# Unpacking 4-bit codes on VectorE: mask and shift with an immediate in place of a second tensor

## The chip, the cores and the metric

The kernel runs on one core of a Trainium2 chip. The metric is device time in microseconds (us) of one launch; the time of a version is the median over its runs. Besides that one execution is profiled, and all rows of a trace below come from it.

## What is computed

One transformer layer over 1024 tokens of width 256, one batch, in float32 at input and output. Cut to what matters:

```python
x = x + layernorm(attention(layernorm(x)))     # 16 heads, causal, low-rank q and kv, rope
x = x + layernorm(ffn(layernorm(x)))

def dequant(W_packed, scales):                 # W_packed: int32, two 4-bit codes in each number
    low, high = W_packed & 15, W_packed >> 4 & 15
    vals = NVFP4_LUT[stack([low, high])]       # 0 .5 1 1.5 2 3 4 6 and their negatives
    return vals * scales                       # one scale for each block of 32

def ffn(x):                                    # Wg, Wu: 2048 x 256; Wd: 256 x 2048
    gate, up = x @ Wg.T, x @ Wu.T
    return (gelu(gate) * up) @ Wd.T
```

## The kernel before

**Engines and order.** Every engine has its own program, and the order in each is written out by hand. The middle of the kernel is a loop over `NQ` quads (a group of 4 heads, one block of 128 keys, up to 512 queries) with four steps each, one for each head; a step is numbered `t`. At each step PE (TensorE) does the score matmuls of one head, three matmuls of float16 parts (L1003, L1005, L1007), behind a shift matmul (L1186), and after a quad the product with the values (L1221). Tables of step numbers (`JOB_STEPS`, `UNIT_STEPS`, `WJOB_STEPS`, `SPREAD_STEPS`, `DEQUANT_STEPS` and others) say at which step other work is put in between. None of them is touched.

**What goes in between.** A *unit* is a matmul of queries and keys whose row maximum is wanted (PE L1152, with a mask matmul L1158 at the diagonal); VectorE (DVE) reduces it from PSUM (`maxima`, L1546). The units, the projections and the weight transposes share three PSUM banks in turn, so PE can start one only when DVE (or ScalarE, ACT) has emptied the bank used three turns before (`aux_free`).

**The weights.** The packed codes come in 12 chunks `q` of 128x512 int32. SyncE loads chunk `q` into one of two buffers of `RAW`. DVE unpacks it in place in `spread(q, part)`: part 0 at step `SPREAD_STEPS[q]`, part 1 a step later. Four instructions of 128x512 int32 turn the codes into the bits of two float16 numbers:

1. L1618: `y = (y << 12) | y`, two tensor inputs (both are `y`)
2. L1622: `t = (y & 0x00070007) << 9` into `BITS`
3. L1625: `y = (y & 0x00080008) << 12` in place
4. L1627: `y = t | y`, and chunk `q` is ready (`s_bits`)

`link` makes each of the first three wait for its own end before the next instruction of DVE. The shift distances 9 and 12 stand in a small tensor `SHIFT` [128, 2], filled by two memsets (L1421) at the start; `by(i)` reads one column of it broadcast to 512 elements, as second tensor input of `scalar_tensor_tensor`.

GpSimd (POOL) then multiplies chunk `q` with its scales (`dequant`, L646, 128x1024, at step `DEQUANT_STEPS[q]`), behind the causal cuts of the probabilities (`cut`, L677) in its queue. PE transposes the product (`wjob`, L1103, two of them for each chunk), ACT copies the high float16 part out (`whi`, L861, L865) and DVE the low part (`wlo`, L1637, L1641). The tail of the attention (projection L1268, norms L1648 to L1681) starts at step `STEP0`, beside the last chunks. When all 24 weight jobs are done, a loop of 32 steps does the feed-forward part (L1351 to L1365), almost all of it on PE.

Of the kernel before, what the change touches and what calls it, by code (L numbers as in the profile page):

```python
# [11 lines left out]
I32 = mybir.dt.int32  # L12
ALU = mybir.AluOpType
# [24 lines left out]
def layer_kernel(nc, x, w_dkv, w_dq, w_kr, w_qc, w_qr, w_uk, w_uv, w_o, gate_w, gate_s, up_w, up_s,  # L38
                 down_w, down_s, rope_cos, rope_sin, out):
    with ExitStack() as ctx:  # L40
        def sb(name, shape, dt=F32):
            return ctx.enter_context(nc.sbuf_tensor(name, shape, dt))
# [21 lines left out]
        WO = sb("WO", [128, 2, E])  # L64
        RAW = sb("RAW", [128, 2, 512], I32)
        BITS = sb("BITS", [128, 512], I32)
        SHIFT = sb("SHIFT", [128, 2], I32)
        DQ = sb("DQ", [128, 2, 1024])
        ident = sb("ident", [128, 128])
        identb = sb("identb", [128, 128], BF16)  # L70
# [162 lines left out]
        def bank(b, w=512):  # L233
            return PS[:, b, 0:w]
# [1155 lines left out]
        def _(dve):  # L1390
            chain = [0]

            def link(ins):

                chain[0] += 1
                ins.then_inc(s_v, 1)
                dve.wait_ge(s_v, chain[0])

            V_ = nc.vector

            def row_stats(k):
                dve.wait_ge(ld_x[k], 16)
                for b in range(XPARTS[k].start, XPARTS[k].stop):
                    i = V_.bn_stats(st6[:, b, :], X[:, b, :])
                link(i)
# [11 lines left out]
                    V_.tensor_scalar(XN[:, b, :], X[:, b, :], mv[:, b, 0:1], rs[:, b:b + 1],  # L1417
                                     ALU.subtract, ALU.mult).then_inc(s_xn, 1)

            for i in range(2):  # L1420
                link(V_.memset(SHIFT[:, i:i + 1], (9, 12)[i]))  # L1421
            row_stats(0)
            row_factors(0)
            row_stats(1)
# [182 lines left out]
                link(V_.tensor_scalar(tmp2, tmp1, gx[:, 10:11], IS * FS, ALU.mult, ALU.mult))  # L1607
                V_.tensor_scalar(CEPS, tmp2, tmp2, EPS, ALU.mult, ALU.mult).then_inc(s_sf, 1)

            def by(i):  # L1610
                return SHIFT[:, i:i + 1].broadcast_to([128, 512])

            def spread(q, part):

                y, t = CODES[q % 2], BITS[:, :]
                if part == 0:
                    dve.wait_ge(ld_raw[q % 2], 16 * (q // 2 + 1))
                    link(V_.scalar_tensor_tensor(out=y, in0=y, scalar=12, in1=y,  # L1618
                                                 op0=ALU.logical_shift_left, op1=ALU.bitwise_or))
                    if q >= 1:  # L1620
                        dve.wait_ge(s_bits, q)
                    link(V_.scalar_tensor_tensor(out=t, in0=y, scalar=0x00070007, in1=by(0),  # L1622
                                                 op0=ALU.bitwise_and, op1=ALU.logical_shift_left))
                else:
                    link(V_.scalar_tensor_tensor(out=y, in0=y, scalar=0x00080008, in1=by(1),  # L1625
                                                 op0=ALU.bitwise_and, op1=ALU.logical_shift_left))
                    V_.tensor_tensor(y, t, y, ALU.bitwise_or).then_inc(s_bits, 1)  # L1627

            def wlo(j):
# [23 lines left out]
            def mlp_out(b):  # L1653
                return PS[:, 4 + b // 2, 256 * (b % 2):256 * (b % 2) + 256]
# [74 lines left out]
            for k in range(NQ):  # L1729
                for s in range(4):  # L1730
                    t = 4 * k + s
                    for j in STEP_JOBS[t]:
                        if j[0] in "RS":
                            turn(*j)
                        if j[0] == "N":
                            nope_low(j[1])
                    for u in at(UNIT_STEPS, t, UNITS_UPTO[0]):
                        maxima(u)
                        if u + 1 in UNITS_UPTO:
                            shift_values(UNITS_UPTO.index(u + 1))  # L1740
                    for j in at(WJOB_STEPS, t):
                        wlo(j)
                    if t >= STEP0:
                        tail(t - STEP0)
                    if t == SCALE_STEPS[0]:
                        scale_maxima()
                    if t == SCALE_STEPS[1]:
                        scale_rows()
                    if t == SCALE_STEPS[2]:
                        scale_factors()  # L1750
                    for part in range(2):
                        for q in at(SPREAD_STEPS, t - part):
                            spread(q, part)

            for k in range(2 * NT):
# [3 lines left out]
                                        in1=bank(k % 2), op0=ALU.add, op1=ALU.mult)\  # L1759
# [3 lines left out]
                                        in1=bank(k % 2), op0=ALU.add, op1=ALU.mult)\  # L1763
# [3 lines left out]
                if k >= 2:  # L1767
                    dve.wait_ge(m_lo, k - 1)
                V_.scalar_tensor_tensor(out=itr[:, k % 2, :], in0=hg[:, k % 2, :],
                                        scalar=KI[:, n:n + 1], in1=bank(2 + k % 2), op0=ALU.mult,  # L1770
                                        op1=ALU.mult).then_inc(m_it, 1)
# [5 lines left out]
            for b in (6, 7):  # L1777
                i = V_.bn_stats(st6[:, b, :], mlp_out(b))
            link(i)
            for b in range(HALF, NB):  # L1780
                i = V_.bn_aggr(mv[:, b, :], st6[:, b, :])
# [4 lines left out]
                                    in1=rs[:, 4:8], op0=ALU.mult, op1=ALU.mult).then_inc(e_nm, 1)  # L1786
# [45 lines left out]
```

## Time and profile before

| | us |
|---|---|
| median of 3 runs | 440.04 |
| lowest and highest | 438.58, 440.17 |
| the profiled execution: its own time | 439.75 |
| its span in the trace | 437.7 |
| PE busy | 405.3 |
| VectorE (DVE) busy | 309.0 |
| ScalarE (ACT) busy | 226.9 |
| GpSimd (POOL) busy | 175.7 |

The span begins with the first instruction and ends with the last; 2.05 us of the execution's own time lie around it. The busy time of PE counts a matmul to its modelled end, and matmuls overlap, so a PE that is busy is not always one that is at its peak: where a stall matters, starts are compared. A row of a timeline gives start, duration, engine, line and operation, and in brackets the idle time before it and what ended it. The clock of PE that the chip granted is full from the first few us on, but for the end.

### The profile page before, as it was taken

What the parts mean: (1) busy time and instruction counts of PE and PEld (TensorE: products, weight loads), DVE (VectorE), ACT (ScalarE), POOL (GpSimd) and SP (SyncE); (2) the same over time, 40 slices, a digit from 0 to 9 for tenths busy, and PEclk for the clock granted to TensorE, in tenths of its full rate; (3) what the DMA queues carried; (4) which work ended last, traced back from release to release, by engine and by line L of the source; (5) the groups of instructions that cost most, each with busy time, mean ns of one, the idle gap of its engine ahead of it and who ended that gap; (6) DMA issues with size and microseconds to landing.
All of it is one profiled execution on the core that took longest, in us unless ns stands there. A gap on an engine that the chain in (4) does not pass through costs nothing.

```text
span 437.7 us, 7484 instructions
## 1 busy us (share of the span) xinstructions
PE 405.3 (93%) x2691; PEld 209.2 (48%) x2691; DVE 309.0 (71%) x593; ACT 226.9 (52%) x350; POOL 175.7 (40%) x212
## 2 busy tenths in 40 slices
PE   2898789999899999999999799999999999999992
PEld 1434335434354344454444354554666566655661
DVE  5488697648995379754889979765776765577654
ACT  2564374764356654568445365565345445544451
POOL 3343253543343643435434354461334433344433
PEclk9989899999999999999999999999999999999998
DMA  9956454455004660036611010000000000000001
GB/s 216 214 105 144 113 141 95 101 134 127 24 1 103 156 151 0 1 79 161 172 24 50 25 49 24 2 1 0 2 0 2 0 2 0 1 12 25 12 1 48
DMA packets 37251, 27.61 MB, mean 63 GB/s; under 512 B 16224, under 2 KB 31328, under 8 KB 37216
## 3 DMA queue, kind: packets, MB, share of 16 engines
q1 hardware_dynamic: 32256, 25.57, 24.3%
q10 hardware_dynamic: 4960, 1.57, 1.8%
q8 instruction: 22, 0.36, 0.4%
q14 instruction: 13, 0.11, 0.1%
HBM read 8.26 MB, written 1.05 MB: 21 GB/s over the span
## 4 chain that ended last, share of the span: by engine, by line
PE 68%; DVE 21%; DMA 3%; issue 3%; ACT 3%; POOL 1%; ACTq 0%; DVEq 0%; POOLq 0%
PE PS L1003 14%; PE PS L1007 13%; PE PS L1005 13%; DVE MXB L1546 10%; PE PS L1358 9%; PE PS L1221 5%; PE PS L1152 4%; DMA WGT<-in_L_attn_W_qr_dram 3%; DVE RAW L1618 2%; PE PS L1186 2%; DVE RAW L1627 2%; DVE RAW L1625 2%; DVE BITS L1622 1%; PE PS L1103 1%; PE PS L1268 1%
## 5 line engine op out<-in xcount | busy, mean ns | idle before, releaser
L874 ACT ACTIVATE PT<-PS,nrm 128x1024 f32<-128x1024 f32 (+3 forms) x96 | 85.8, 901 | 73.8 <-PE PS L1007 73.5
L1546 DVE TENSOR_REDUCE MXB<-PS 128x1 f32<-128x512 f32 (+3 forms) x152 | 90.7, 653 | 11.5 <-PE PS L1158 8.4
L723 POOL TENSOR_TENSOR QQ<-PT,QQ 128x512 f16<-128x512 f32 x32 | 37.1, 1160 | 85.2 <-ACT QQ L983 85.2
L1003 PE MATMUL PS<-QQ,KK 128*128 128x512 f16 (+3 forms) x192 | 62.3, 328 | 1.3 <-issue 1.3
L1007 PE MATMUL PS<-QQ,KK 128*128 128x512 f16 (+3 forms) x192 | 61.8, 326 | 0.0
L1005 PE MATMUL PS<-QQ,KK 128*128 128x512 f16 (+3 forms) x192 | 61.8, 326 | 0.0
L1152 PE MATMUL PS<-KK,QQ 128*128 128x512 f16 (+3 forms) x192 | 51.3, 327 | 8.0 <-DVE MXB L1546 5.1
L969 ACT ACTIVATE PT<-PS,SM 128x512 f32<-128x512 f32 x32 | 22.0, 688 | 59.1 <-PE PS L1007 59.1
L677 POOL TENSOR_SCALAR_AFFINE_SELECT PT<-PT 128x256 f32<-128x256 f32 x64 | 28.2, 449 | 56.1 <-ACT PT L874 56.1
L1358 PE MATMUL PS<-WP,QQ 128*128 128x256 f16 x384 | 47.2, 273 | 0.7 <-ACT QQ L983 0.5
L1358 PEld LDWEIGHTS PS<-WP,QQ 128*128 128x128 f16 x384 | 37.4, 98 | 12.0 <-ACT QQ L983 0.8
L1221 PE MATMUL PS<-PT,V 128*17 128x512 f32 (+3 forms) x384 | 40.1, 491 | 0.1
L1762 DVE SCALAR_TENSOR_TENSOR PT<-PT,PS 128x512 f32<-128x512 f32 x32 | 22.0, 688 | 25.4 <-ACT PT L976 25.4
L1758 DVE SCALAR_TENSOR_TENSOR PT<-PT,PS 128x512 f32<-128x512 f32 x32 | 22.0, 687 | 18.6 <-ACT PT L969 18.0
L611 POOL TENSOR_TENSOR KST<-STG,KST 128x512 f16<-128x512 f32 x16 | 19.0, 1188 | 36.9 <-ACT STG L825 36.8
L646 POOL TENSOR_TENSOR DQ<-RAW,SG 128x1024 f32<-128x1024 f16 x12 | 23.0, 1914 | 24.2 <-DVE RAW L1627 21.1
L1152 PEld LDWEIGHTS PS<-KK,QQ 128*128 128x128 f16 x192 | 17.5, 97 | 29.7 <-DVE MXB L1546 15.4
L630 POOL TENSOR_TENSOR WP<-STG,WP 128x512 f16<-128x512 f32 x16 | 18.9, 1186 | 23.4 <-ACT WP L846 23.4
L1003 PEld LDWEIGHTS PS<-QQ,KK 128*128 128x128 f16 x192 | 18.7, 97 | 18.6 <-issue 8.1
L976 ACT ACTIVATE PT<-PT,SM 128x512 f32<-128x512 f32 x32 | 23.1, 721 | 6.5 <-DVE PT L1758 6.5
L1007 PEld LDWEIGHTS PS<-QQ,KK 128*128 128x128 f16 x192 | 18.8, 98 | 13.8
L1511 DVE TENSOR_TENSOR STG<-PS,CA 128x512 f32<-128x512 f32 x16 | 11.0, 690 | 20.0 <-PE PS L1007 17.8
(200 smaller groups left out, 771.4 us busy)
## 6 DMA issues: line engine op xcount, KB each, us to landing
KK<-KST SPq DMA_DIRECT2D x28, 128.0 KB, 2.3
STG<-STG SPq DMA_DIRECT2D x48, 64.0 KB, 2.0
QQ<-QN SPq DMA_DIRECT2D x24, 128.0 KB, 2.3
QQ<-WP SPq DMA_DIRECT2D x24, 128.0 KB, 2.3
KK<-KR SPq DMA_DIRECT2D x8, 256.0 KB, 4.3
QQ<-QN SPq DMA_DIRECT2D x16, 64.0 KB, 2.0
QQ<-WP SPq DMA_DIRECT2D x16, 64.0 KB, 2.0
RAW<-L_ffn_gate_W_packed_dram SPq DMA_DIRECT2D x4, 256.0 KB, 3.3
```

Of the source, the lines that this page charges most:

```text
L646: nc.gpsimd.tensor_tensor(DQ[:, q % 2, :].rearrange("p (b k) -> p b k", k=QB), codes, sc.unsqueeze(2).broadcast_to([128, 32, QB]), ALU.mul ...
L677: nc.gpsimd.affine_select(out=o, in_=o, compare_op=ALU.is_ge, fill=0.0, base=0, pattern=[[0, 2], [1, 128]], channel_multiplier=-1).then_in ...
L723: nc.gpsimd.tensor_tensor(IH[:, k % 3, 1, :], itr[:, k % 2, :], IH[:, k % 3, 0, :], ALU.subtract).then_inc(m_lo, 1)
L874: nc.scalar.activation(PT[:, k % 2, 2 * p:2 * p + 2, 0:w], PS[:, 2 * p:2 * p + 2, 0:w], ACT.Exp, scale=ESC).then_inc(s_ex, 1)
L976: nc.scalar.activation(inn[:, k % 2, :], inn[:, k % 2, :], ACT.Tanh, scale=KT[:, n:n + 1]).then_inc(m_th, 1)
L1003: nc.tensor.matmul(out_, lhs[0], rhs[0], start=start, stop=False, skip_group_check=not check)
L1005: nc.tensor.matmul(out_, lhs[0], rhs[1], start=False, stop=False, skip_group_check=not check)
L1007: return nc.tensor.matmul(out_, lhs[1], rhs[0], start=False, stop=stop, skip_group_check=not check)
L1152: mm = nc.tensor.matmul(PS[:, b, w * i:w * i + w], QQ[:, n % 3, h0 + i, 0, 128 * s:128 * s + 128], KK[:, g % 2, h0 + i, 0, k0:k1], start=( ...
L1221: mm = nc.tensor.matmul(PS[32 * h:32 * h + DH + 1, 4, start(k):512], V[:, b, HG * g + h, :], PT[:, k % 2, h, 0:512 - start(k)], start=(b = ...
L1358: mm = nc.tensor.matmul(o, lh, WD[i % 2][:, n, :], start=(n == 0 and i == 0 and a % 2 == 0), stop=(n == NT - 1 and i == 2), skip_group_che ...
L1546: V_.tensor_reduce(MXB[:, n % 2, part, s, h0:h0 + nh], bank(aux_bank("unit", u), nh * (k1 - k0)).rearrange("p (h t) -> p h t", h=nh), AX.X ...
```

## The change

The two instructions of `spread` that mask and shift take the shift distance as a second immediate, in the form with one tensor input and two constants (`tensor_scalar`), in place of the form with a scalar and two tensor inputs. `SHIFT`, its two memsets and `by` go. No instruction is moved on any engine, and all tables stay.

```diff
-        SHIFT = sb("SHIFT", [128, 2], I32)
...
-            for i in range(2):
-                link(V_.memset(SHIFT[:, i:i + 1], (9, 12)[i]))
...
-            def by(i):
-                return SHIFT[:, i:i + 1].broadcast_to([128, 512])
-
             def spread(q, part):
...
-                    link(V_.scalar_tensor_tensor(out=t, in0=y, scalar=0x00070007, in1=by(0),
-                                                 op0=ALU.bitwise_and, op1=ALU.logical_shift_left))
+                    link(V_.tensor_scalar(t, y, 0x00070007, 9, ALU.bitwise_and,
+                                          ALU.logical_shift_left))
                 else:
-                    link(V_.scalar_tensor_tensor(out=y, in0=y, scalar=0x00080008, in1=by(1),
-                                                 op0=ALU.bitwise_and, op1=ALU.logical_shift_left))
+                    link(V_.tensor_scalar(y, y, 0x00080008, 12, ALU.bitwise_and,
+                                          ALU.logical_shift_left))
                     V_.tensor_tensor(y, t, y, ALU.bitwise_or).then_inc(s_bits, 1)
```

## Rows read from the trace of the kernel before

**Rows 1.** The page: busy time by engine, and the chain that ended last by engine
```profile
PE 405.3 (93%) x2691; PEld 209.2 (48%) x2691; DVE 309.0 (71%) x593; ACT 226.9 (52%) x350; POOL 175.7 (40%) x212
...
PE 68%; DVE 21%; DMA 3%; issue 3%; ACT 3%; POOL 1%; ACTq 0%; DVEq 0%; POOLq 0%
```

**Rows 2.** One line's instructions: duration ns min/median/max, first and last start us, forms
```profile
L1618 DVE SCALAR_TENSOR_TENSOR RAW<-RAW x12: 677/868/1997, 105.6 to 271.3; 128x512 int32<-128x512 int32 x12
...
L1622 DVE SCALAR_TENSOR_TENSOR BITS<-RAW,SHIFT x12: 691/692/776, 106.6 to 272.6; 128x512 int32<-128x512 int32 x12
...
L1625 DVE SCALAR_TENSOR_TENSOR RAW<-RAW,SHIFT x12: 679/690/924, 108.3 to 274.0; 128x512 int32<-128x512 int32 x12
...
L1627 DVE TENSOR_TENSOR RAW<-BITS,RAW x12: 691/692/775, 109.1 to 274.7; 128x512 int32<-128x512 int32 x12
```

**Rows 3.** Groups of DVE by line and form: busy us, mean ns of one | idle before
```profile
L1673 DVE TENSOR_SCALAR CA<-PS,mv,rs 128x256 f32<-128x256 f32 x8 | 4.3, 537 | 0.0
...
L1701 DVE TENSOR_TENSOR STG<-PS,rc 128x256 f32<-128x256 f32 x8 | 3.4, 424 | 0.3
...
L1681 DVE TENSOR_SCALAR STG<-X,mv,rs 128x256 f32<-128x256 f32 x8 | 3.2, 404 | 0.0
...
L1602 DVE TENSOR_SCALAR SM<-SM 128x16 f32<-128x16 f32 x1 | 1.2, 1198 | 0.0
```

**Rows 4.** Timeline of PE behind chunk 0: start, us, line, [idle before <-releaser]
```profile
110.42 0.40 PE L1168 MATMUL PS<-identb,NM 128*128 128x128 bf16 x4 [0.20 <-DVE MXB L1546]
...
111.61 0.99 PE L1152 MATMUL PS<-KK,QQ 128*128 128x512 f16 x3 [0.21 <-DVE MXB L1546]
112.81 0.39 PE L1152 MATMUL PS<-KK,QQ 128*128 128x512 f16 x1 [0.21 <-DVE MXB L1546]
```

**Rows 5.** Timeline of DVE behind chunk 1
```profile
126.64 1.29 DVE L1546 TENSOR_REDUCE MXB<-PS 128x1 f32<-128x512 f32 x2 [0.23 <-PE PS L1158]
```

**Rows 6.** Timeline of PE beside and behind chunks 2 and 3
```profile
166.27 0.33 PE L1007 MATMUL PS<-QQ,KK 128*128 128x384 f16 x1
166.72 0.39 PE L1152 MATMUL PS<-KK,QQ 128*128 128x512 f16 x1
...
178.46 0.34 PE L1152 MATMUL PS<-KK,QQ 128*128 128x384 f16 x1 [0.20 <-DVE MXB L1546]
```

**Rows 7.** Timeline of PE beside chunks 4 to 7
```profile
228.11 0.60 PE L1152 MATMUL PS<-KK,QQ 128*128 128x512 f16 x2 [0.21 <-DVE MXB L1546]
...
235.47 0.34 PE L1152 MATMUL PS<-KK,QQ 128*128 128x384 f16 x1 [0.20 <-DVE MXB L1546]
...
242.37 0.39 PE L1152 MATMUL PS<-KK,QQ 128*128 128x512 f16 x1 [0.79 <-DVE KK L1637]
...
245.35 0.27 PE L1007 MATMUL PS<-QQ,KK 128*128 128x256 f16 x1
247.55 0.39 PE L1152 MATMUL PS<-KK,QQ 128*128 128x512 f16 x1 [1.93 <-DVE MXB L1546]
247.77 0.22 PE L1158 MATMUL PS<-maskb,identb 128*128 128x128 bf16 x1
```

**Rows 8.** Timeline of DVE beside chunks 4, 6 and 7
```profile
224.24 1.29 DVE L1546 TENSOR_REDUCE MXB<-PS 128x1 f32<-128x512 f32 x2 [0.20 <-PE PS L1152]
...
237.32 1.53 DVE L1618 SCALAR_TENSOR_TENSOR RAW<-RAW 128x512 int32<-128x512 int32 x1
...
242.83 1.93 DVE L1618 SCALAR_TENSOR_TENSOR RAW<-RAW 128x512 int32<-128x512 int32 x1
```

**Rows 9.** Timeline of POOL beside chunks 6 and 7
```profile
236.40 1.92 POOL L646 TENSOR_TENSOR DQ<-RAW,SG 128x1024 f32<-128x1024 f16 x1
...
241.93 0.41 POOL L677 TENSOR_SCALAR_AFFINE_SELECT PT<-PT 128x256 f32<-128x256 f32 x1 [2.81 <-ACT PT L874]
242.31 1.91 POOL L646 TENSOR_TENSOR DQ<-RAW,SG 128x1024 f32<-128x1024 f16 x1
```

**Rows 10.** Timeline of PE behind chunk 11
```profile
275.88 1.13 PE L1268 MATMUL PS<-WO,STG 128*128 128x256 f32 x4 [0.21 <-DVE CA L1673]
```

## The prediction

> **What bounds the kernel now.** I read the page first. PE is busy for 405.3 of 437.7 us, but the chain of waits that ended last lies only for 68% on PE and for 21% on DVE [rows 1]: there are stretches in which PE waits for a PSUM bank that DVE has still to empty. The 12 chunks of codes are unpacked in such stretches, so the second view was the four lines of `spread` [rows 2]. Each undisturbed instruction takes 691 ns; only L1618, the first of each four, is often longer, up to 1997 ns. The third view is the timeline of PE around each chunk, and here one has to count with care: a saving on DVE gives back no more than the time that PE stands still behind it. That time is small at most chunks and large at 241 to 248 us [rows 7].
>
> How a stall is counted: a matmul of 512 columns lets the next one start 0.22 us later (247.55 to 247.77), and one of 256 columns half of that, 0.11. From 245.35 the next start was due at 245.46 and came at 247.55, so PE lost 2.09 us, where the bracket says 1.93 [rows 7]. A bracket is thus some 0.16 short, since it counts from the modelled end, and I add 0.16 to each bracket of a PE row.
>
> **The price of the new form.** 24 instructions (12 at L1622, 12 at L1625) change form. No `tensor_scalar` of this size or of int32 is in the trace, so it is bounded. The upper bound is no gain, 691 ns, the present duration at one element per step. The lower one comes from float32 rows [rows 3]. From PSUM, 256 elements take 424 ns with tensors alone (L1701) and 537 ns as `tensor_scalar` with two per-partition scalars (L1673): two such scalars cost 113 ns. L1681 is the same instruction with its tensor in SBUF and takes 404 ns, so without the scalars 291 ns, 133 less than 424. The element rate at one per step is (691 - 424) / 256 = 1.04 ns, 267 ns for 256 elements; 133 is half of it. One tensor in SBUF therefore runs at two elements per step. With the fixed part 424 - 267 = 157 ns, 512 elements take 157 + 267 = 424 ns. I take this end: the row it rests on has the same operation, both tensors in SBUF, and no scalars to fetch in the new form. So each saves 691 - 424 = 267 ns, and 24 of them 6.4 us of DVE. That is also the largest gain that I allow for.
>
> [...]
>
> **Removed at the start.** Two memsets go, in front of a wait for the input. DVE has idle time there, so I cost them at nothing; without this cover they would bring a gain of the size of the two memsets, far below one of the terms here.
>
> **What comes back, chunk by chunk.** A chunk saves 0.53 us on DVE.
> - *Chunk 0.* PE then stalls at 110.42, 111.61 and 112.81, each for 0.36 or 0.37 us [rows 4]. All are ended by the reduction L1546 in a DVE that runs without a break. The sum of 1.1 is more than the 0.53 saved, so all of it comes back: **0.53**.
> - *Chunk 1.* No stall of PE follows before DVE itself idles and waits for PE (0.23 us at 126.64 and as much again at the next pair) [rows 5]. DVE is only idle for longer: **0**. The work that hides it is PE's own; were PE faster here, at most 0.53 would show.
> - *Chunks 2 and 3.* 1.07 us are saved on DVE, but PE stalls only for 0.29 at 166.72 (166.27 plus 0.16 for 384 columns) and for 0.36 at 178.46 [rows 6]. The first lies behind one saved instruction, 0.27; the second is taken whole: 0.27 + 0.36 = **0.63**.
> - *Chunks 4 and 5.* Behind the first saved instruction of chunk 4 DVE waits for PE, 0.20 us at 224.24 [rows 8], so that one is lost. The second is worth 0.27 at the stall of 0.37 at 228.11. With 0.53 more from chunk 5, the stall of 0.36 at 235.47 goes too [rows 7]. PE is 0.27 + 0.36 = **0.63** earlier, and DVE 0.80.
> - *Chunks 6 and 7.* Here a third engine comes in. L1618 of chunk 6 starts at 237.32 and takes 1.53 us, while POOL's L646 runs from 236.40 to 238.32; L1618 of chunk 7 starts at 242.83 and takes 1.93, beside an L646 from 242.31 to 244.22 [rows 8, 9]. Both end some 0.54 us after L646: DVE is held by POOL when both want SBUF. Those L646 start behind a cut (L677) whose probabilities come from ACT and PE (the bracket of 241.93), so they come earlier only by PE's 0.63. DVE's 0.80 is cut to 0.63 at chunk 6. Two instructions later it is 0.63 + 0.53 = 1.16, and the stall at 242.37 (0.95) gives PE another 0.53. At chunk 7 DVE is cut to 0.63 once more and gains 0.53 again, so that the stall of 2.09 at 247.55 ends 1.16 us earlier, by as much as PE is earlier already, and stays as long as it was. Together **0.53**.
> - *Chunks 8 to 11.* The weight jobs follow ACT's copies and PE here, and the only stall behind these chunks that DVE ends is that of 0.37 at 275.88 [rows 10]. The 1.07 us of chunks 10 and 11 cover it: **0.37**.
>
> Sum: 0.53 + 0 + 0.63 + 0.63 + 0.53 + 0.37 = 2.69 us. From 439.75, the profiled execution's own time, that gives 437.06. That execution is 0.29 below the median of 440.04, so against the median it is 437.35; I write **437.2**, between the two. What is late next are the same banks: PE still stalls for about 2.1 us at 247, where L1618 stands behind L646.
>
> **The rivals.**
> 1. *The race for SBUF is won.* With the shifts above, L1618 of chunk 7 comes to 242.83 - 1.16 = 241.67, and POOL's L646 to 242.31 - 0.63 = 241.68: a tie. If DVE is first, its 1.93 us become 0.69, and PE's stall at 247.55 has room for these 1.24 us. The time is then 436.0. For it speaks that a waiting DVE is served before POOL's next instruction, since L1618 ended soon after one L646. Against it: POOL's queue is full there, a cut directly ahead of L646 [rows 9].
> 2. *Most is spent elsewhere.* The stalls of 0.36 us are each near the size of one saving, and shifting them can open others (a wait for the exponentials, for instance). If only chunk 0 and the large stall at 242.37 pay, the gain is about 1.1 and the time 438.8.
> 3. *The change does not do what it says.* int32 with masks and shifts stays at one element per step, 691 ns. Nothing is gained: 440.0. For it: every doubled row is float32 [rows 3].
> 4. *Slower: the one-tensor form waits for POOL.* L1602 is a `tensor_scalar` of 16 elements with constants and took 1198 ns [rows 3], about 1.0 us of it wait, while L1622 and L1625 are rarely disturbed today (medians 692 and 690, [rows 2]). If each of the 24 met such a wait, DVE would lose 24 x (1.0 - 0.27) = 17.5 us. The share that reaches PE is 2.69 / 6.4 = 0.42, so 7.3 us: 447. It decides from a mean added wait of 0.27 us on; slower by 2.2 us takes 0.49. Against it: L1618, with two tensors, waits as well, so the form before is held by the same rule.
>
> The Trainium skill ("SBUF — State Buffer", "SBUF: two separate sides") says that a two-port VectorE instruction holds the pair shared with GpSimd against every GpSimd instruction, and a two-tensor one only against those that read SBUF. This speaks for rival 4; but POOL's long instructions here all read SBUF [rows 9], so the number of conflicts would hardly change.
>
> **How the numbers follow.** Forecast 0.46, race won 0.16, mostly spent elsewhere 0.19, no doubling 0.13, slower 0.06. The range from 434.8 to 439.8 takes in the first three with 1.2 us below the second, and reaches into the fourth as far as runs of one kernel spread (438.58 to 440.17); left out are a part of the fourth, the fifth, and a gain of over 5 us. What a measurement here can tell from no change is about 0.5%, 2.2 us, so 437.8 is the border. The forecast lies only 0.6 below it: of its 0.46 I give 0.42 to faster and 0.04 to the same; with the race won and 0.02 of the third, faster has 0.60. The same has 0.04 + 0.17 + 0.13 = 0.34, slower 0.06.
>
> **What the profile of the changed kernel would show.** L1622 and L1625 at about 424 ns each would show the price right, at 691 wrong. The stalls of PE behind chunks 0, 2 and 3 should be gone, and the wait at chunk 1 be longer on DVE. L1618 of chunk 7 at about 0.7 us means that the race was won; at 1.9 or more the cut held. If medians of the two lines rise above 700 ns, rival 4 is at work. The prediction is wrong if PE comes to the feed-forward loop less than 1 or more than 5 us earlier than before.

## The result and the profile after

| | before | the change |
|---|---|---|
| median, us | 439.64 (9 runs) | 437.07 (9 runs) |
| lowest and highest | 438.07, 440.17 | 434.85, 439.46 |
| ratio, 95% interval | | 0.9931 [0.9907, 0.9955] |
| the profiled execution | 439.75, span 437.7 | 439.46, span 437.5 |

The change is faster by 0.7%, some 3.0 us by the ratio and 2.6 by the medians. The profiled execution happens to be the slowest of its nine, with a mean granted clock of 0.977 where the one of before had 0.988. Its span says nearly nothing about the change (0.2 us less); its rows, taken stretch by stretch, say a lot. The clock does not make the gain of the medians: over its nine runs the change has a mean of 0.988, and the 87 runs of the kernel before in the experiments below have 0.986 to 0.987. A difference of 0.001 is some 0.4 us of 437 by an estimate, of the 2.6 to 3.0.

The page: busy time by engine, and the chain that ended last.
```profile
PE 405.9 (93%) x2691; PEld 210.5 (48%) x2691; DVE 303.4 (69%) x591; ACT 227.0 (52%) x350; POOL 174.8 (40%) x212
...
PE 79%; DVE 11%; DMA 3%; issue 3%; ACT 3%; POOL 1%; ACTq 0%; DVEq 0%; POOLq 0%
```
DVE is busy for 5.6 us less, and its share of the chain fell from 21% to 11% [rows 1].

The unpacking by line (duration ns min/median/max); L1612, L1616, L1619 are L1618, L1622, L1625 of before.
```profile
L1612 DVE SCALAR_TENSOR_TENSOR RAW<-RAW x12: 677/817/2057, 106.1 to 271.2; 128x512 int32<-128x512 int32 x12
...
L1616 DVE TENSOR_SCALAR BITS<-RAW x12: 426/427/679, 107.1 to 272.1; 128x512 int32<-128x512 int32 x12
...
L1619 DVE TENSOR_SCALAR RAW<-RAW x12: 416/426/670, 108.7 to 273.4; 128x512 int32<-128x512 int32 x12
```
692 and 690 ns became 427 and 426 [rows 2]. That fits two elements per step for int32 as well, and the 424 worked out from float32 rows was right.

PE at the places of [rows 4, 6, 7].
```profile
110.59 0.39 PE L1167 MATMUL PS<-identb,NM 128*128 128x128 bf16 x4
...
111.66 0.99 PE L1151 MATMUL PS<-KK,QQ 128*128 128x512 f16 x3 [0.21 <-DVE MXB L1543]
112.86 0.39 PE L1151 MATMUL PS<-KK,QQ 128*128 128x512 f16 x1 [0.21 <-DVE MXB L1543]
...
166.15 0.33 PE L1006 MATMUL PS<-QQ,KK 128*128 128x384 f16 x1
166.34 0.39 PE L1151 MATMUL PS<-KK,QQ 128*128 128x512 f16 x1
...
177.90 0.34 PE L1151 MATMUL PS<-KK,QQ 128*128 128x384 f16 x1
...
241.20 0.39 PE L1151 MATMUL PS<-KK,QQ 128*128 128x512 f16 x1 [0.67 <-DVE KK L1631]
...
244.17 0.27 PE L1006 MATMUL PS<-QQ,KK 128*128 128x256 f16 x1
246.14 0.39 PE L1151 MATMUL PS<-KK,QQ 128*128 128x512 f16 x1 [1.69 <-DVE MXB L1543]
```
The brackets at the shift transpose (110.59) and at 177.90 are gone, and the gap at 166 shrank from 0.29 to 0.03. The long stall is still there: from 244.28 to 246.14, 1.86 us.

To read the gain off two traces, take the same matmul in both and subtract its starts. I took the difference at the edges of each chunk's stretch (times of before):

| stretch, chunks | start less before: from, to | gained | forecast |
|---|---|---|---|
| 108 to 114, chunk 0 | +0.53, +0.05 | 0.48 | 0.53 |
| 114 to 160, chunk 1 | +0.05, +0.03 | 0.02 | 0 |
| 160 to 182, chunks 2, 3 | +0.03, -0.53 | 0.56 | 0.63 |
| 220 to 236, chunks 4, 5 | -0.46, -1.05 | 0.59 | 0.63 |
| 236 to 247.6, chunks 6, 7 | -1.05, -1.41 | 0.36 | 0.53 |
| 247.6 to 251.5 | -1.41, +0.26 | -1.67 | not foreseen |
| 262 to 277, chunks 8 to 11 | +0.26, -0.22 | 0.48 | 0.37 |

The places of the chunks gave 2.49 us together, against 2.69 in the forecast. The table starts with +0.53, which has nothing to do with the chunks. At 24 us the execution of the change was 1.15 us earlier than the other, and between 44 and 52 us it lost 1.67 us: a wait of PE at 45 us was 0.6 us longer, and its clock was at 0.71 and 0.50 in the windows of 44 to 48 and 48 to 52 us, where the one of before had 1.00 and 0.57. So the clock of the kernel before is not full all the way from the first us to the end, as the text ahead of the prediction has it; it also had 0.60 in 20 to 24 us. The lead of 1.15 us at the start is not the two memsets either: experiments that kept them reach 24 us by 1.3 to 2.6 us earlier than the kernel before, and ones without them anywhere from 3.1 us earlier to 1.1 later.

The row with -1.67 is the clock. By windows of 4 us in the trace of the change (busy us of PE, PEld, DVE, ACT, POOL, then PEclk):
```profile
244.00:248.00 4.00, 2.15 (x16) 1.14 (x13) 3.93 (x8) 0.17 (x1) 0.15 (x1) 0.89 0.20 70
248.00:252.00 4.00, 4.00 (x33) 2.41 (x31) 2.70 (x6) 1.20 (x2) 0.41 (x1) 0.69 0.00 0
```
and before, at the same work:
```profile
245.00:249.00 4.00, 1.92 (x17) 0.93 (x14) 3.93 (x7) 0.05 (x1) 0.76 (x1) 1.00 0.22 70
249.00:253.00 4.00, 4.00 (x48) 2.91 (x46) 3.28 (x8) 2.25 (x4) 0.77 (x2) 1.00 0.00 0
```
Behind the long stall the granted clock was at 1.2 GHz for a part of the stretch (mean 0.69), where before it stayed at 2.4 GHz (1.00), although PE had stood still for longer there. The matmuls of 256 columns that follow one another by 0.11 us before (249.08, 249.19, 249.30) do so by 0.21 here. So the stall can, but need not, be followed by the lower level, and one execution of each cannot tell how often. The runs can, as far as means go: the nine of the change have spans of 432.9 to 433.8 us where the mean clock was 0.989 or more (four runs), and of 435.0 to 437.5 where it was 0.977 to 0.985 (five). This spread of 4.6 us is larger than the gain, so two single runs say nothing about it.

### The profile page after: what moved, and what is told of

It reads as the page before. It is cut to its first block, busy times and chain, and to the rows that moved or that the text cites. A ratio compares the mean times of both kernels' runs of the same rounds, so it can differ in the third digit from the quotient of the medians.

```text
span 437.5 us, 7481 instructions
## 1 busy us (share of the span) xinstructions
PE 405.9 (93%) x2691; PEld 210.5 (48%) x2691; DVE 303.4 (69%) x591; ACT 227.0 (52%) x350; POOL 174.8 (40%) x212
## 3 DMA queue, kind: packets, MB, share of 16 engines
HBM read 8.26 MB, written 1.05 MB: 21 GB/s over the span
## 4 chain that ended last, share of the span: by engine, by line
PE 79%; DVE 11%; DMA 3%; issue 3%; ACT 3%; POOL 1%; ACTq 0%; DVEq 0%; POOLq 0%
PE PS L1002 16%; PE PS L1006 14%; PE PS L1004 14%; PE PS L1357 9%; PE PS L1220 7%; PE PS L1151 6%; DVE MXB L1543 5%; PE PS L1185 3%; DMA WGT<-in_L_attn_W_qr_dram 3%; PE PS L1102 1%; PE PS L1267 1%; PE PS L1157 1%; PE PS L1034 1%; ACT PT L873 1%; DVE RAW L1612 1%
## 5 line engine op out<-in xcount | busy, mean ns | idle before, releaser
L1002 PE MATMUL PS<-QQ,KK 128*128 128x512 f16 (+3 forms) x192 | 62.8, 331 | 1.9 <-issue 1.9
L1006 PE MATMUL PS<-QQ,KK 128*128 128x512 f16 (+3 forms) x192 | 62.5, 329 | 0.0
L1004 PE MATMUL PS<-QQ,KK 128*128 128x512 f16 (+3 forms) x192 | 62.5, 329 | 0.0
L676 POOL TENSOR_SCALAR_AFFINE_SELECT PT<-PT 128x256 f32<-128x256 f32 x64 | 27.1, 432 | 56.8 <-ACT PT L873 56.7
L645 POOL TENSOR_TENSOR DQ<-RAW,SG 128x1024 f32<-128x1024 f16 x12 | 23.0, 1915 | 24.1 <-DVE RAW L1621 20.2
```

What stands on the lines that cost most here:

```text
L645: nc.gpsimd.tensor_tensor(DQ[:, q % 2, :].rearrange("p (b k) -> p b k", k=QB), codes, sc.unsqueeze(2).broadcast_to([128, 32, QB]), ALU.mul ...
L676: nc.gpsimd.affine_select(out=o, in_=o, compare_op=ALU.is_ge, fill=0.0, base=0, pattern=[[0, 2], [1, 128]], channel_multiplier=-1).then_in ...
L1002: nc.tensor.matmul(out_, lhs[0], rhs[0], start=start, stop=False, skip_group_check=not check)
L1004: nc.tensor.matmul(out_, lhs[0], rhs[1], start=False, stop=False, skip_group_check=not check)
L1006: return nc.tensor.matmul(out_, lhs[1], rhs[0], start=False, stop=stop, skip_group_check=not check)
```

## The experiments

**The time on DVE, or the form itself?** Behind each of the 24 instructions DVE does a reduction that nobody reads.
```diff
+            def pad(i):
+                dve.wait_ge(s_vs, 1)
+                dve.wait_ge(s_const, 12)
+                V_.tensor_reduce(SM[:, 7, i % NT:i % NT + 1],
+                                 V[:, 0, :, :].rearrange("p h c -> p (h c)")[:, 0:185], AX.X,
+                                 ALU.max)
```


> The one-tensor form stays, and behind each of the 24 instructions DVE gets a reduction of 185 elements (one input, which takes about the 267 ns that were saved). Theory (what counts is the time on DVE): the gain is gone, ratio to the kernel before 1.000 within 0.003, some 439.6 us, and PE stands still behind chunks 0, 2 and 3 as it did before. Rival (it is the form itself, one tensor in place of two, that frees SBUF for POOL, or the clock): the ratio stays near 0.993.

Measured: 438.93 us, 0.9988 [0.9966, 1.0009], no difference from the kernel before. The two lines in question by form (busy us, mean ns), with the padding:
```profile
L1610 DVE TENSOR_REDUCE SM<-V 128x1 f32<-128x185 f32 x24 | 8.3, 346 | 0.8
...
L1623 DVE TENSOR_SCALAR BITS<-RAW 128x512 int32<-128x512 int32 x12 | 5.3, 441 | 0.4
L1627 DVE TENSOR_SCALAR RAW<-RAW 128x512 int32<-128x512 int32 x12 | 5.2, 433 | 0.0
```
The new form is there and as short as in the change, and the gain is gone within the interval. The 0.993 of the rival lies outside the interval. It is the time on DVE that counts. The match is not exact: from 105 to 300 us PE still gains 0.84 us on the trace of before, in small steps at most of the chunks. Why is open: an instruction with its padding delays the next one by 0.73 us (230.61 to 231.34) where the old form took 0.72 (244.80 to 245.52), so the padding has the right size.

**One half of the chunks.** New form for chunks 0 to 3 alone.
```diff
+                    if q < 4:
+                        link(V_.tensor_scalar(t, y, 0x00070007, 9, ALU.bitwise_and,
+                                              ALU.logical_shift_left))
+                    else:
+                        link(V_.scalar_tensor_tensor(out=t, in0=y, scalar=0x00070007, in1=by(0),
...
```


> Only chunks 0 to 3 use the new form, chunks 4 to 11 the old one. Theory (a stall gives back at each chunk what its size allows): PE is 1.0 to 1.2 us earlier from 180 us on against a trace with the same clock before, ratio 0.9975. Rival (all of the gain comes from the long stall near 247 us): PE is no earlier beyond 250 us, ratio 1.000.

Measured: 439.26 us, 0.9985 [0.996, 1.0011]. The interval holds both expectations. The trace tells them apart: the start of the same matmul less that of before goes from -0.11 at 108 us to -0.58 behind chunk 0 and -1.07 behind chunk 3, then stays (-0.95 at 236). So these chunks give 0.47 and 0.57 us by themselves, as in the change (0.48 and 0.56), and chunks 4 to 7 nothing with the old form. At 247 to 251 this trace too lost 1.4 us, at a mean clock of 0.58 in 246 to 250.

**No unpacking at all**, for what is left to be had. The kernel leaves out the four instructions and builds its weights from the raw codes.
```diff
                 if part == 0:
                     dve.wait_ge(ld_raw[q % 2], 16 * (q // 2 + 1))
...
+                    V_.memset(BITS[:, q:q + 1], 0).then_inc(s_bits, 1)
```


> This kernel leaves out the unpacking: the four instructions of each chunk are replaced by one memset of a single column, so the weights are built from raw codes. Theory (PE is held by DVE only at the banks behind the chunks): the stalls of PE at 110 to 113, 166, 178 and 228 to 248 us vanish, some 6.5 us together, so 433 us, ratio 0.985. Rival (DVE bounds the whole middle part): most of the 27 us of DVE come back, under 425 us.

Measured: 433.78 us, 0.9866 [0.9834, 0.9899]. Between 220 and 252 us, by windows, this kernel and then the one before:
```profile
220.00:252.00 32.00, 30.76 (x263) 15.92 (x262) 20.70 (x41) 17.22 (x26) 14.36 (x21) 1.00 0.13 37
```
```profile
220.00:252.00 32.00, 28.01 (x227) 13.30 (x226) 30.64 (x47) 13.87 (x19) 12.12 (x16) 1.00 0.12 34
```
10 us less of DVE make only some 2.8 us more of PE's time busy here; by the starts of the same matmuls PE gains 4.0 us in this stretch. Over the whole kernel all of the unpacking is worth 5.9 us, as the theory had it (433 us), and not the 38.6 that its four lines take on DVE in the kernel before. The change got about half of the possible with 5.6 of these 38.6.

**DVE's backlog, or the place of chunk 7?** Chunks 4 and 5 go to where DVE is idle for a good part, around 190 to 210 us; their loads are issued earlier too.
```diff
-        SPREAD_STEPS = [39, 51, 83, 93, 132, 139, 146, 148, 157, 163, 167, 170]
-        DEQUANT_STEPS = [40, 52, 88, 101, 132, 145, 149, 154, 159, 162, 163, 173]
+        SPREAD_STEPS = [39, 51, 83, 93, 107, 111, 146, 148, 157, 163, 167, 170]
+        DEQUANT_STEPS = [40, 52, 88, 101, 116, 120, 149, 154, 159, 162, 163, 173]
```


> New form, and chunks 4 and 5 are loaded, unpacked and scaled some 20 steps earlier (steps 107 and 111 in place of 132 and 139), where DVE is a third busy. Theory (DVE's backlog between 222 and 248 us causes the long stall near 246): the backlog is 5 us smaller there, the stalls at 227, 241 and 246 shrink by 2 to 3 us together, ratio 0.987, 434 us. Rival (the stall near 246 is set by POOL's L646 and the first instruction of chunk 7, whatever DVE's backlog): no more than 0.5 us against the change, ratio 0.992.

Measured: 437.75 us, 0.9951 [0.9928, 0.9974]: my theory (0.987) fell. The rival's 0.992 lies just outside the interval too, on the better side, but the stall does what it said. PE's long stall, and DVE and POOL ahead of it:
```profile
242.45 0.27 PE L1005 MATMUL PS<-QQ,KK 128*128 128x256 f16 x1
244.68 0.39 PE L1150 MATMUL PS<-KK,QQ 128*128 128x512 f16 x1 [1.96 <-DVE MXB L1542]
```
```profile
239.93 0.90 DVE L1611 SCALAR_TENSOR_TENSOR RAW<-RAW 128x512 int32<-128x512 int32 x1
240.87 2.02 DVE L1615 TENSOR_SCALAR BITS<-RAW 128x512 int32<-128x512 int32 x1
```
```profile
240.25 2.35 POOL L644 TENSOR_TENSOR DQ<-RAW,SG 128x1024 f32<-128x1024 f16 x1
```
DVE had no backlog (it idled for 0.51 us up to 237.06), but the stall is still 2.12 us. This time L1611 was served before POOL's product, which was stretched to 2.35 us, and the next instruction, the new one-tensor form, was held for 2.02 us in its place. Winning the race for the first instruction, my first rival, only hands the wait to the second. Two more things cost time in this trace: PE's lead on the trace of before fell by 0.8 us between 182 and 206 us, beside the moved chunks, and behind the long stall the clock was at 0.57 in 246 to 250.

**Chunk 7 behind the row maxima.** In the new form, then in the old one.
```diff
-        SPREAD_STEPS = [39, 51, 83, 93, 132, 139, 146, 148, 157, 163, 167, 170]
+        SPREAD_STEPS = [39, 51, 83, 93, 132, 139, 146, 151, 157, 163, 167, 170]
```


> New form, and only chunk 7 is unpacked three steps later (step 151 in place of 148), behind three row maxima. Theory after the runs so far (the long stall near 246 is the row maximum that stands on DVE behind the four instructions of chunk 7, the first of which waits for POOL's L646): the stall of 1.9 us goes, and with it the half clock that followed it at 247 in the trace of the change; ratio to before 0.986, 433.5 us. Rival (the bank is late for another reason, ACT's or POOL's): ratio 0.993, the stall stays.

> Old form (two tensors), chunk 7 three steps later. Theory: the stall goes here as well, without the new form, ratio 0.994, some 437 us, and the new form is worth about 3 us on top (against the same kernel in the new form). Rival (the stall needs the shorter instructions to go): ratio 1.000.

Measured: 437.0 us, 0.9932 [0.9905, 0.9959] and 439.58 us, 1.0004 [0.9983, 1.0025]. The stall near 246 did go in both, but not the time: 437.0 is the time of the change without the move. In the new form, DVE, PE and POOL a little later:
```profile
246.38 0.67 DVE L1543 TENSOR_REDUCE MXB<-PS 128x4 f32<-128x512 f32 x1
247.09 1.90 DVE L1552 TENSOR_TENSOR MXB<-MXB 128x16 f32<-128x16 f32 x1
249.03 0.35 DVE L1557 TENSOR_SCALAR NM<-MXB 128x16 bf16<-128x16 f32 x1
```
```profile
249.91 0.27 PE L1167 MATMUL PS<-identb,NM 128*128 128x128 bf16 x2 [2.57 <-DVE NM L1558]
```
```profile
247.05 1.91 POOL L645 TENSOR_TENSOR DQ<-RAW,SG 128x1024 f32<-128x1024 f16 x1 [2.33 <-PE PS L1102]
```
PE's lead on the trace of before grew by 3.15 us from 220 us to the place where it needs the shifts of the softmax, and there PE waited for 2.74 us (247.17 to 249.91). A merge of 16 numbers per partition, which takes 0.17 us elsewhere, took 1.90; POOL's product of chunk 7 had begun 0.04 us before it. So the stall was not removed but for the most part moved, and 1.73 of its 2.74 us lie in one instruction of no size at all. In the old form the merge took 1.61, PE waited for 2.61 us, and behind that the clock fell (0.59 in 253 to 257). The mean clock of its twelve runs is 0.983, where the kernel before has 0.986 beside them, so a part of what the move gained in the old form went to the clock; in the new form it is 0.9865.

**The product later as well** (step 156 in place of 154, chunk 7 at 153).


> New form, chunk 7 five steps later (153) and its product with the scales at step 156. Theory: as the run with step 151 within 0.5 us, since both are behind the maxima of step 150: 433.5 us. If DVE's wait for POOL at the new place matters, the two differ by up to 1.3 us.

Measured: 436.55 us, 0.9924 [0.9898, 0.9951]; inside 0.5 us of the one above, but not at the 433.5 expected. PE loses 0.90 us in front of a weight transpose (L1102) and 1.67 us in front of L1167, together 2.57, close to the 2.74 of the run above. The cause is not quite the same: the merge took only 0.79 us, but now the four instructions of chunk 7 (246.40 to 248.81) stand on DVE right ahead of the last row maxima. The profiled execution then had a clock of 0.57 in 252 to 256.

**Chunks 4 to 7 early.** The loads of chunks 6 and 7 go to steps 117 and 121.
```diff
+        SPREAD_STEPS = [39, 51, 83, 93, 107, 111, 122, 139, 157, 163, 167, 170]
+        DEQUANT_STEPS = [40, 52, 88, 101, 116, 120, 149, 154, 159, 162, 163, 173]
```


> New form, chunks 4 to 7 unpacked at steps 107, 111, 122 and 139, so that none is unpacked between 237 and 247 us. Theory: as the run with chunk 7 later, plus the stalls at 227 and 241 us: ratio 0.983, 432.2 us. Rival (DVE is held by POOL at the new places as well, and rows maxima at 205 to 220 come late): ratio 0.990.

Measured: 436.41 us, 0.9926 [0.99, 0.9953]. That is above both expectations (0.983 and 0.990); only the rival's lies at the edge of the interval. The long stall near 246 is gone and nothing took its place there. But PE lost 1.95 us at 208, behind the early chunk 6:
```profile
210.38 0.32 PE L1150 MATMUL PS<-KK,QQ 128*128 128x384 f16 x1 [1.79 <-issue]
```
"issue" means that the profile saw no engine as the releaser; DVE was not late there either. That left the DMAs of queries and keys, which stand in SyncE's queue behind the load of chunk 6.

**Chunk 6 back to step 132.** Chunks 6 and 7 take the places that 4 and 5 had. First in the new form, then in the old.
```diff
+        SPREAD_STEPS = [39, 51, 83, 93, 107, 111, 132, 139, 157, 163, 167, 170]
+        DEQUANT_STEPS = [40, 52, 88, 101, 116, 120, 149, 154, 159, 162, 163, 173]
...
+                for q in at([10, 10, 55, 59, 103, 104, 117, 121, 159, 160, 164, 174], t, 2):
+                    load_codes(q)
```


> New form, chunks 4 to 7 unpacked at steps 107, 111, 132 and 139: 4 and 5 where DVE is a third busy, 6 and 7 at the places that 4 and 5 had. Theory (what moved in the last runs is where an instruction with SBUF inputs meets POOL's L645 just ahead of a maximum or a shift that PE waits for): neither the stall of 1.95 us at 208 of the run with 4 to 7 early nor the one near 246 is left, ratio 0.988, 434.5 us. Rival (a collision comes up at each new place, so that the sum stays): ratio 0.993.

> The same order with the old form (two tensors). Theory (the new form is worth what DVE's stalls give back; with chunks 4 to 7 at places where DVE has idle time, little of theirs is left): the two differ by some 1.5 us, that is 436 us, ratio 0.992. Rival (the form is worth its whole 6.4 us of DVE, or its 2.6 us, on any order): ratio 0.994 or more.

Measured: 435.53 us, 0.9898 [0.9877, 0.992], and 438.89 us, 0.9986 [0.9971, 1.0002]. The new form on this order is faster than the kernel before by 1.0%, the best so far. By the starts, PE gains 3.1 us on the trace of before between 236 and 247.6 us, where both long stalls are gone, and loses 0.8 us near 203 us beside the moved chunks. The forms are 3.4 us apart where I expected 1.5, so the idea that little of chunks 4 to 7 would be left was wrong. A part of the 3.4 can be the clock: the trace of the old form fell to 0.61 in 212 to 216 us, behind a stall of 2.18 us, and the mean clocks of the runs are 0.9865 in the old form and 0.9887 in the new.

**The loads of chunks 6 and 7 later** (steps 125 and 129 in place of 117 and 121).


> New form, the order of the run with chunks 4 to 7 at steps 107, 111, 132 and 139, but the loads of chunks 6 and 7 are issued at steps 125 and 129 in place of 117 and 121. Theory (PE's stall at 210 us waits for queries whose DMAs stand in SyncE's queue behind the load of chunk 6, which itself waits for the product of chunk 4): that stall of 0.67 us goes, ratio 0.988, 434.8 us. Rival (it is POOL's product of chunk 5 at 208 us that makes the queries or keys late): no change, 0.990.

> The same with the old form. Theory (the difference of 3.4 us between the two forms on that order held 1.5 us of the stall at 211 us, 2.18 against 0.67): it comes 1.5 to 2 us nearer, ratio 0.993, and the new form is worth 2 us or less here. Rival: the forms stay 3 us apart, ratio 0.996 or more.

Measured: 435.05 us, 0.9899 [0.988, 0.9919], and 438.01 us, 0.9971 [0.9955, 0.9987]. PE at the place of the stall, with the earlier loads and with the later ones:
```profile
210.38 0.32 PE L1150 MATMUL PS<-KK,QQ 128*128 128x384 f16 x1 [0.51 <-issue]
```
```profile
210.25 0.33 PE L1150 MATMUL PS<-KK,QQ 128*128 128x384 f16 x1
210.41 0.22 PE L1156 MATMUL PS<-maskb,identb 128*128 128x128 bf16 x1
210.47 0.33 PE L1150 MATMUL PS<-KK,QQ 128*128 128x384 f16 x1
```
The stall is gone, and nothing but the two loads was moved, so it hung on SyncE's queue, as the theory has it; in the old form it shrank from 2.18 to 1.11 us. The time of the new form moved by less than the comparison can tell (0.9898 and 0.9899). The forms stay 3.0 us apart, now at the same mean clock (0.985 in both): here the rival was right. The old form is faster than the kernel before here too, by 0.3% and clear of the interval. By the starts of the same matmuls, of 3.3 us between the two traces 0.5 lie at chunk 0, 0.4 at chunks 2 and 3, 1.4 between 196 and 212 us at the moved chunks 4 and 5, 0.6 between 212 and 236, and 0.5 behind 262 us. Moved chunks do not stop to cost; the old form stalled PE for 1.35 us in front of a weight transpose at 199 us, which the new one does not.

## Why the prediction was right

*The price of an instruction.* Forecast 424 ns from float32 rows of half the size, measured 427 and 426; the bound of 691 and with it the third rival is out. The Trainium skill ("VectorE: DVE Perf Modes", perf-mode tier table) has columns for bf16 and for fp32 in SBUF (four times and twice the single rate for `tensor_scalar`) and for PSUM, and none for int32; its "Vector Engine (DVE) Microarchitecture Reference", section 5.1, ties the doubled rate with both read ports to one source in SBUF and not to a type. The trace agrees with the second: 427 ns for int32 with a mask and a shift.

*The count of stalls.* It gave 2.69 us; by the places of the trace it was 2.49, by the medians of nine runs each 2.57, and by the ratio 3.0 (2.0 to 4.1 by its interval). The sum was right and its terms were too, within 0.17 each [rows 4, 6, 7, 10]. The largest miss is chunks 6 and 7, 0.36 for 0.53, and that it is no larger is luck: the text had the stall at 242.37 give 0.53 and the one at 247.55 nothing, and the trace has 0.12 and 0.24. The term for chunks 8 to 11 came out above what the text held possible (0.48 for a stall of 0.37); where the other 0.11 comes from was not looked into.

*Chunk 1 as nothing.* 0.02 measured, hidden as said: the pair of brackets on DVE is unchanged, and the added idle time (0.45 us) lies in front of a copy for the weights.

*The cut by POOL.* The wait was there as written, but the cut at chunk 6 was larger than the forecast has it. L1612 of chunk 6 and of chunk 7 on DVE, and POOL's product beside each:
```profile
236.41 1.80 DVE L1612 SCALAR_TENSOR_TENSOR RAW<-RAW 128x512 int32<-128x512 int32 x1
...
241.66 2.06 DVE L1612 SCALAR_TENSOR_TENSOR RAW<-RAW 128x512 int32<-128x512 int32 x1
243.75 0.68 DVE L1616 TENSOR_SCALAR BITS<-RAW 128x512 int32<-128x512 int32 x1
```
```profile
235.75 1.91 POOL L645 TENSOR_TENSOR DQ<-RAW,SG 128x1024 f32<-128x1024 f16 x1
...
241.25 1.91 POOL L645 TENSOR_TENSOR DQ<-RAW,SG 128x1024 f32<-128x1024 f16 x1
243.74 0.41 POOL L676 TENSOR_SCALAR_AFFINE_SELECT PT<-PT 128x256 f32<-128x256 f32 x1 [0.57 <-ACT PT L873]
```
Both waits grew (1.53 to 1.80, 1.93 to 2.06) [rows 8, 9] by what DVE had gained over POOL, and both end some 0.55 us after L645. To compare with the forecast, take off the 0.46 us that PE was ahead at 220 us. POOL's product beside chunk 6 then came 0.19 us earlier, and not 0.63: it stands behind a cut whose probabilities come from the scores of 234.42, ahead of the stall at 235.47 where PE got most of its gain (0.19 ahead in front of it, 0.58 behind). So DVE left that wait 0.18 us earlier, PE was 0.71 ahead at 242.37 in place of 1.16, and DVE came to chunk 7 0.71 earlier in place of 1.16. There POOL's product was 0.60 earlier, as forecast (0.63). The race that the text has as a tie was thus lost by 0.41 us, and it was DVE that came late to it. Behind it L1616 took 0.68 us beside a cut of POOL, so that chunk 7 gave 0.37 on DVE and not 0.53: 0.58 + 0.37 = 0.95 is what PE was ahead at 247.55.

*The slower rival.* One-tensor instructions are held by POOL too, up to 0.68 us in the change and 2.02 us in the run with chunks 4 and 5 early, but the mean rose only to 462 ns for each of the two lines, 35 above the median, where the rival needed 270. The Trainium skill ("SBUF — State Buffer", "SBUF: two separate sides") has the one that starts first hold the shared pair for its whole instruction; the traces agree in the collisions shown here (a wait until 0.55 us behind POOL's end where POOL began first, and a product of 2.35 us for 1.91 where L1611 did).

*What the text had wrong.* It named the banks near 247 as what is late next, and I then took this for a backlog of DVE. The runs showed that it is one collision, of the unpacking of chunk 7 with POOL's product ahead of a maximum, and that a long wait reappeared in front of the shifts of the softmax near 250 us and, through SyncE's queue, at 210 us, before an order without one was found. And the text took the clock as full: the executions of the change lie up to 4.6 us apart, the slower ones at the lower mean clocks.

## What to carry to other kernels

A `tensor_scalar` with two immediates in place of a broadcast second tensor took 427 ns for 691 on 128x512 of int32, and costs nothing else; look for constants that are stored as tensors only to have a second operand. Of a saving on an engine that is not the bottleneck, count stall by stall what the bottleneck can take: here 2.5 of 6.4 us, and the count was right to a few tenths. Steps tuned by hand can want a second look apart from any such change: moving four chunks and their loads was worth 1.4 us in the new form by the ratios (0.9899 against 0.9931; 2.0 by the medians) and 1.3 us in the old one (0.9971, against the kernel before). The first of the two is no larger than what the intervals leave open. So the two savings add up as far as the runs can tell, and that the new form opened the way to the other order is not shown.

## What the runs showed of the hardware

An instruction of 16 elements per partition on VectorE took 1.90 us in place of 0.17, and the profile shows no other reason than a GpSimd product of 1.91 us that had begun 0.04 us before. Small instructions on the way to a wait of TensorE deserve to be kept clear of long GpSimd instructions as much as large ones.

After a stall of TensorE near 246 us its granted clock fell to the 1.2 GHz level for a part of the next microseconds in the trace of the change (0.69 in 248 to 252) and stayed at 2.4 GHz in that of before, which had stalled for 0.2 us more. The other traces say as little: of the fourteen, six fall to the lower level in the middle of the kernel (the change, chunks 0 to 3 alone, chunks 4 and 5 early, the old form with chunk 7 late, chunk 7 and its product later, the old form in the new order), each within 1.6 us behind a stall of 1.9 to 2.6 us (in one of them two, of 0.90 and 1.67), and four had such a stall without it (1.8 to 2.7 us). The four whose stalls all stay under 1.4 us there do not fall. What decided it was not settled: no run here changed the clock alone.
